# Self-attention scores of head pairs: two 64-row matmuls against one matmul over 128 zero-padded rows

## The edit

Before, the two heads of a pair are two matmuls with 64 rows each, on row halves 0 to 63 and 64 to 127, issued alternately into two banks. After, K is kept once for each head of the pair with the other head's 64 rows set to zero, and one matmul over all 128 rows, against the unsplit Q of the pair, gives the scores of one head; banks are filled one after another. The number of matmuls (96 for a half, 256 columns each) is the same. GpSimd zeroes the unused rows, ACT and DVE write K in two instructions of 64 rows where they wrote it in one of 128, and the order in which the banks map to heads changes with the loops.

```diff
-        KT_hi = sb(EARLY + 32768, "KT_hi", [P, HP, T], FR)
-        KT_lo = sb(EARLY + 49152, "KT_lo", [P, HP, T], FR)
+        KT_hi = sb(EARLY + 32768, "KT_hi", [P, HP, 2, T], FR)
+        KT_lo = sb(EARLY + 49152, "KT_lo", [P, HP, 2, T], FR)
...
             pool.wait_ge(sem("ln_done"), 2)
             pool.wait_ge(sem("sw_lo"), 2)
+            for h in range(2):
+                rows = slice(64 * h, 64 * h + 64)
+                nc.gpsimd.memset(f32(KT_hi[rows, :, 1 - h, :]), 0.0).then_inc(sem("kt_zeroed"), 1)
+                nc.gpsimd.memset(f32(KT_lo[rows, :, 1 - h, :]), 0.0).then_inc(sem("kt_zeroed"), 1)
+            pool.wait_ge(sem("kt_zeroed"), 4)
...
             def k_hi_of(half, j):
                 use = USE_K[half] + j
                 act.wait_ge(sem("b_made"), use + 1)
-                nc.scalar.copy(KT_hi[:, j, :], use_bank(use)).then_inc(sem("b_hi"), 1)
+                for h in range(2):
+                    rows = slice(64 * h, 64 * h + 64)
+                    ins = nc.scalar.copy(KT_hi[rows, j, h, :], use_bank(use)[rows, :])
+                ins.then_inc(sem("b_hi"), 1)
...
             for j in range(HP):
                 q_hi_of(0, j)
+            act.wait_ge(sem("kt_zeroed"), 4)
...
             def k_lo_of(half, j):
                 dve.wait_ge(sem("b_hi"), 2 * HP * half + HP + j + 1)
-                nc.vector.tensor_tensor(KT_lo[:, j, :], use_bank(USE_K[half] + j), f32(KT_hi[:, j, :]),
-                                        ALU.subtract).then_inc(sem("b_done"), 1)
+                for h in range(2):
+                    rows = slice(64 * h, 64 * h + 64)
+                    ins = nc.vector.tensor_tensor(KT_lo[rows, j, h, :], use_bank(USE_K[half] + j)[rows, :],
+                                                  f32(KT_hi[rows, j, h, :]), ALU.subtract)
+                ins.then_inc(sem("b_done"), 1)
...
-                        out=SC[rows, g0:g0 + 2, :], in0=blocks[rows, 0:4:3, 64 * h:64 * h + 64],
+                        out=SC[rows, 2 * i:2 * i + 2, :], in0=blocks[rows, 0:4:3, 64 * h:64 * h + 64],
...
-            def score_banks(half, i):
-
-                j = i // 4
+            def score_bank(half, i):
+                n, w = i // 2, i % 2
+                j, h = n // 2, n % 2
                 if i % 4 == 0:
                     pe.wait_ge(sem("b_done"), USE_K[half] + j + 1)
-                banks = [take(s_use(half, i + h)) for h in range(2)]
-                _, w = score_place(i)
+                out_bank = take(s_use(half, i))
                 window = slice(2 * w * P, 2 * (w + 1) * P)
                 for r in range(2):
-                    keys = slice((2 * w + r) * P, (2 * w + r + 1) * P)
-                    at = slice(2 * P * r, 2 * P * (r + 1))
-                    for n, (K, Q) in enumerate(((KT_hi, QT_hi), (KT_hi, QT_lo), (KT_lo, QT_hi))):
-                        for h in range(2):
-                            rows = slice(64 * h, 64 * h + 64)
-                            ins = nc.tensor.matmul(banks[h][:, at], K[rows, j, keys], Q[rows, j, window],
-                                                   start=(n == 0), stop=(n == 2))
-                            if n == 2 and r == 1:
-                                ins.then_inc(sem("b_made"), 1)
+                    g = 2 * w + r
+                    keys = slice(g * P, (g + 1) * P)
+                    ins = three(pe, out_bank[:, 2 * P * r:2 * P * (r + 1)],
+                                [((KT_hi[:, j, h, keys], KT_lo[:, j, h, keys]),
+                                  (QT_hi[:, j, window], QT_lo[:, j, window]))])
+                ins.then_inc(sem("b_made"), 1)
...
-            for i in range(0, S_BANKS, 2):
-                score_banks(0, i)
+            for i in range(S_BANKS):
+                score_bank(0, i)
```

More of the change, by code:

```diff
@@ L846, in s_use @@
             return USE_S[half] + i + (HP if half == 1 and i >= S_EARLY else 0)
-        def score_place(i):
-            return 2 * (i // 4) + i % 2, i // 2 % 2
         def use_bank(use):
@@ L1297, in scores_of @@
                 dve.wait_ge(sem("b_made"), use + 1)
-                n, w = score_place(i)
-                g0 = n * TT + 2 * w
                 blocks = use_bank(use).rearrange("p (a c) -> p a c", c=2 * SD)
@@ L1454, in tensor_heads @@
             values(0)
-            for i in range(0, S_EARLY, 2):
-                score_banks(1, i)
+            for i in range(S_EARLY):
+                score_bank(1, i)
             turn_values(0)
-            for i in range(S_EARLY, S_BANKS, 2):
-                score_banks(1, i)
+            for i in range(S_EARLY, S_BANKS):
+                score_bank(1, i)
             values(1)
```

## The program it belongs to

```python
x = x + _L0_xattn_ref(_layernorm(x), ctx_1024, ...)
x = x + _L0_attn_ref(_layernorm(x), L0_attn_WQ, L0_attn_WK, L0_attn_WV_down, L0_attn_WV_up)
x = x + _L0_ffn_ref(_layernorm(x), ...)

def _L0_attn_ref(inputs, WQ, WK, WV_down, WV_up):      # x here: 8 x 64 x 512, d = 64
    Q = jnp.einsum('bse,ned->nbsd', inputs, WQ)
    K = jnp.einsum('bse,ned->nbsd', inputs, WK)
    scores = jnp.einsum('nbsd,nbSd->nbsS', K, Q) / jnp.sqrt(jnp.float32(d))
    scores = jnp.triu(scores)
    scores = jnp.where(scores == 0, jnp.finfo(jnp.float32).min, scores)
    attn = jax.nn.softmax(scores, axis=-1)
    inp_down = jnp.einsum('bse,ned->nbsd', inputs, WV_down)
    v_down = jnp.einsum('nbss,nbsd->nbsd', attn, inp_down)
    V = jnp.einsum('nbsd,nde->nbse', v_down, WV_up)
    return inputs + jnp.mean(V, axis=0)
```

## Where the time went without the edit

| what | value |
|---|---|
| median of 3 runs | 1432.51 us (1432.14 to 1433.56) |
| the profiled execution: time, span | 1433.56 us, 1431.5 us |
| granted TensorE clock, mean | 0.974 |
| PE busy | 1331.0 us (93%) |
| DVE busy | 937.2 us (65%) |
| ACT busy | 759.0 us (53%) |
| GpSimd (POOL) busy | 101.6 us (7%) |
| chain that ended last: PE, DVE, issue, DMA | 70%, 14%, 6%, 5% of the span |

### Profiler output for the unedited kernel

One profiled execution on the slowest core, in us unless ns is written; L12 is line 12 of the kernel. 1 busy time (PEld: TensorE's weight loads), 2 busy tenths in 40 slices (PEclk: granted clock), 3 DMA queues, 4 the chain that ended last, 5 costly groups with the idle time before them and its releaser, 6 DMA issues.

```text
span 1431.5 us, 21997 instructions
## 1 busy us (share of the span) xinstructions
PE 1331.0 (93%) x7407; PEld 1151.9 (80%) x7408; DVE 937.2 (65%) x1498; ACT 759.0 (53%) x1320; POOL 101.6 (7%) x75
## 2 busy tenths in 40 slices
PE   5999999999999999999999999956898799999995
PEld 4888888899889889888898889845777577878774
DVE  3666666667567666666666666648489836578772
ACT  3455565566556555555555555533332526578770
POOL 0000000000000000000000000063243120000001
PEclk9999999999999999999999999977899899999997
DMA  5121011110101112112101110570548357399983
GB/s 191 55 71 49 27 44 44 33 44 22 52 19 50 29 33 59 29 29 60 33 26 44 44 33 16 105 176 16 106 122 305 130 198 257 133 338 343 341 284 96
DMA packets 129443, 146.15 MB, mean 102 GB/s; under 512 B 66408, under 2 KB 69864, under 8 KB 129392
## 3 DMA queue, kind: packets, MB, share of 16 engines
q1 hardware_dynamic: 128128, 141.49, 32.1%
q0 software_dynamic: 1280, 4.20, 0.9%
HBM read 125.02 MB, written 20.12 MB: 101 GB/s over the span
## 4 chain that ended last, share of the span: by engine, by line
PE 70%; DVE 14%; issue 6%; DMA 5%; ACT 4%; SPq 1%; DVEq 0%; POOL 0%; ACTq 0%; POOLq 0%
PE ps_scores L151 12%; PE ps_scores L153 12%; PE ps_scores L152 12%; PE ps_out L779 6%; PE ps_turn L767 5%; PE ps_scores L756 5%; PE ps_turn L665 2%; DVE stat L621 2%; PE ps_scores L2009 2%; PE ps_scores L2007 2%; PE ps_scores L2008 2%; DMA wu_raw<-in_L_ffn_W_dram 2%; DMA b1rows<-b_parts 2%; DVE Ks L531 2%; DVE wu_lo L1903 1%
## 5 line engine op out<-in xcount | busy, mean ns | idle before, releaser
L531 DVE SCALAR_TENSOR_TENSOR Ks<-ps_scores,bkc,Ks 64x384 fp32r<-64x384 f32 (+2 forms) x254 | 160.5, 632 | 147.9 <-ACT Ks L415 144.8
L151 PE MATMUL ps_scores<-cT_hi,Wkv_hi 128*128 128x384 f32 (+2 forms) x508 | 184.6, 363 | 6.4 <-DVE Wkv_lo L553 6.4
L493 ACT ACTIVATE Pr<-ps_scores,stat 128x705 f32<-128x705 f32 (+1 forms) x128 | 119.6, 934 | 115.5 <-DVE stat L621 115.5
L153 PE MATMUL ps_scores<-cT_hi,Wkv_lo 128*128 128x384 f32 (+2 forms) x508 | 175.4, 345 | 0.0
L152 PE MATMUL ps_scores<-cT_lo,Wkv_hi 128*128 128x384 f32 (+2 forms) x508 | 175.0, 344 | 0.0
L415 ACT ACTIVATE Ks<-ps_scores,bkc 64x384 fp32r<-64x384 f32 (+2 forms) x254 | 149.6, 589 | 43.0 <-PE ps_scores L153 41.2
L151 PE MATMUL ps_scores<-Wkv_hi,cT_hi 128*128 128x512 f32 (+1 forms) x412 | 170.6, 414 | 0.5 <-DVE Ks L531 0.5
L480 ACT CAST PT<-ps_turn 128x512 fp32r<-128x512 f32 (+2 forms) x256 | 110.2, 483 | 110.4 <-PE ps_turn L767 109.6
L537 DVE TENSOR_TENSOR Vs<-ps_scores,Vs 128x512 fp32r<-128x512 f32 (+1 forms) x103 | 71.2, 691 | 148.9 <-ACT Vs L419 148.3
L153 PE MATMUL ps_scores<-Wkv_hi,cT_lo 128*128 128x512 f32 (+1 forms) x412 | 162.4, 394 | 0.0
L152 PE MATMUL ps_scores<-Wkv_lo,cT_hi 128*128 128x512 f32 (+1 forms) x412 | 161.8, 393 | 0.0
(11 more groups left out here) (355 smaller groups left out, 2455.0 us busy)
## 6 DMA issues: line engine op xcount, KB each, us to landing
wu_raw<-in_L_ffn_W_dram SPq DMA_DIRECT2D x64, 1024.0 KB, 7.5
raw<-in_ctx_dram SPq DMA_DIRECT2D x16, 768.0 KB, 4.6
raw<-in_ctx_dram SPq DMA_DIRECT2D x8, 1024.0 KB, 5.3
raw<-in_ctx_dram SPq DMA_DIRECT2D x8, 512.0 KB
sorted_x<-zeros SPq DMA_DIRECT2D x1, 4096.0 KB, 15.1
sorted_out<-zeros SPq DMA_DIRECT2D x1, 4096.0 KB, 25.6
o_heads<-U SPq DMA_DIRECT2D x56, 64.0 KB, 1.7
oA<-o_heads SPq DMA_DIRECT2D x8, 448.0 KB, 9.4
```

The source lines that it names most:

```text
L151: nc.tensor.matmul(out_ap, sh, mh, start=(i == 0), stop=False)
L153: last = nc.tensor.matmul(out_ap, sl, mh, start=False, stop=(i == len(pairs) - 1))
L493: nc.scalar.activation(Pr[:, i % 2, 0:VALID[c]], S_cols(c, 0, VALID[c]), ACT.Exp, bias=stat[:, 0, c, i:i + 1], accum_out=stat[:, 1, c, i:i ...
L531: ins = nc.vector.scalar_tensor_tensor(out=Ks[c][64:128, j, o:o + wide], in0=acc[64 * h:64 * h + 64, 0:wide], scalar=bkc[:, j:j + 1], in1= ...
```

## On the chip

New time over old: 1.0070, so slower.

The changed kernel took 1444.37 us (median; 1438.57 to 1444.81), beside 1432.33 us for the kernel before on the same chip. The ratio is 1.0070, with a 95% interval of 1.0053 to 1.0087: slower by about 10.0 us (1432.33 x 0.0070), where 5.5 us had been forecast. The two medians lie 12.0 us apart, inside the interval.

The account below looks back on a forecast made before the run. It took VectorE to bound the score stage before and TensorE after; in half 1 TensorE's path (5.3 us) and VectorE's (5.4 us) meet, later stages pass the delay on: +5.5 us, 1438.0 us, range 1434.5 to 1442.0.

Parts of the forecast that it names:

- the score stage of half 0 (the first 8 heads) loses 4.0 us, all of which reaches half 1: Score stage, half 0: 96 full-row matmuls take 11.3 us against 7.3, so TensorE leaves 4.0 us later and stays busy.
- the last score of half 1 is masked and stored 1.4 us later relative to the half's start: Half 1, VectorE's path: last score masked about 1.4 us later, as VectorE was already near its own pace.
- VectorE's path to `vd`: Half 1: VectorE's path gives 4.0 + 1.4 = 5.4 us, meeting TensorE's 4.0 + 4.0 - 2.7 = 5.3 us.
- the split copies of K hide in gaps, and the zeroing costs some tenths in the layer norm: K copies: ScalarE and VectorE about 0.6 us more per pair, inside gaps; zeroing may slow layer norm by tenths, in range.
- later stages pass the delay on: Stages after the attention: they start from TensorE's end and pass the delay on, sum +5.5 us.
- The rival: Expert stage: early weight transfers take the delay back, about 1433 us; chances given: within 0.2% 0.09, faster 0.03.
- the prediction's sum: Whole kernel: +5.5 us, giving 1438.0 us.

## Looking back

### Why the prediction was right in direction and wrong in size

The prediction was 1438.0 us, between 1434.5 and 1442.0, and slower with a chance of 0.88. The kernel was slower, but by about 10.0 us (ratio 1.0070, 1.0053 to 1.0087), and its 1444.37 us lie above the range.

**The main cause.** The change gives up the overlap of two matmuls. Two 64-row matmuls on different row halves run at the same time, a pair every 0.12 us; a matmul over 128 rows has the array to itself, one every 0.12 us. With nothing but the full-row matmuls put into the old kernel (no zeros, no split copies; each score then the sum of both heads) it took 1441.99 us beside 1431.06, 10.9 us more (ratio 1.0076, 1.0055 to 1.0097), as much as the whole change cost. In the traces of the change the loss of the overlap is 4.20 us in the scores of the first 8 heads and 1.44 us up to the softmax of the second 8, and 2.58 us more through a collision of VectorE and GpSimd that it makes. The Trainium skill, page "TensorEngine Tiling (Array Packing)", section "Key Properties", says that different tiles of the array can load weights and multiply in parallel. The trace agrees: pairs start together every 0.12 us.

**Step: the score stage of half 0 (the first 8 heads) loses 4.0 us, all of which reaches half 1. Right.** The stage went from 7.32 to 11.52 us, 4.20 more, and the stretch from there to the first score of half 1 gave back only 0.19 us.

**Step: the last score of half 1 is masked and stored 1.4 us later relative to the half's start. Right.** The mask instruction behind it starts 14.78 us after the first score matmul of the half, before 13.34: 1.44 more.

**Step: VectorE's path to `vd`, the weighted values that TensorE needs after the softmax, then gives 4.0 + 1.4 us, and TensorE's wait for `vd`, 2.7 us before, vanishes. Wrong, and this is the step that failed.** It took the softmax of half 1 as fixed. Its first instruction, the mask, went from 1.55 to 4.13 us, because GpSimd's subtraction of a weight block ran over it, and `vd` came 2.58 us later still, so that TensorE's wait was 3.06 us and not nothing. A chain that the prediction did not follow leads there: TensorE turns the values of half 0 behind 12 score banks, ScalarE copies them, then copies the last weight block, and that releases GpSimd's subtraction of 4.6 us. This chain moved with TensorE by 4.03 us in half 1, VectorE's own by 1.44. So the subtraction slid 4.03 - 1.44 = 2.59 us further over the mask, which is what the softmax lost. The kernel before had the edge of this collision in plain sight: GpSimd's subtraction ended at 1088.79, 0.46 us behind the mask's start at 1088.33.

Two runs show that the collision costs, and a third that it was the change that made it. With ScalarE's weight copy moved ahead, so that GpSimd was done long before, the changed kernel had a mask of 1.23 us and took 1438.06 us (1.0038, 1.0022 to 1.0054), 5.4 us above the kernel before, about the 5.5 us of the prediction's sum, which had no collision in it; and TensorE no longer waited for `vd`, as forecast. That this matches so well is in part luck, as behind `vd` 1.10 us were lost that the sum did not have (19.55 us to the last addition into `x_sum`, 18.45 before). With GpSimd's subtraction held back in the old kernel, that kernel took 1439.73 us (1.0060, 1.0042 to 1.0077). The weight copy moved ahead in the old kernel changed nothing (1.0008, 0.9993 to 1.0023).

The delay is a full stop, not sharing: in the changed kernel GpSimd ended at 1094.25 (1089.64 + 4.61) and the mask at 1095.35, 1.1 us behind it, about its length alone. The same 1.1 us stand between the two ends in every trace in which GpSimd began first and the two overlapped, however long the overlap: the mask took 1.52, 1.55, 1.80, 4.13 and 4.15 us. The Trainium skill, page "SBUF — State Buffer", section "Who interferes with whom", says that VectorE and GpSimd share a pair of SBUF ports as an exclusive lock held for a whole instruction, and that a tensor_scalar in a two-port mode and an instruction with two SBUF inputs both contend for it. The trace agrees for both kinds: the mask of 1.23 us took 4.13, and the addition of 2.29 us took 6.59 where GpSimd had begun first.

**Step: the split copies of K hide in gaps, and the zeroing costs some tenths in the layer norm. Right as far as the runs can tell, but only in this kernel.** The layer-norm instruction took 0.91 us in place of 0.55, and the full-row matmuls without zeroing and split copies cost as much as the whole change did, within intervals of 2 to 3 us either way. VectorE's part of a split copy took 1.39 us in place of 0.69, about the 0.6 us forecast. With the matmuls still paired, the padded layout and its copies cost 3.6 us (ratio 1.0025, 1.0006 to 1.0044). The trace shows 1.42 of them in the score stage of half 0 (8.74 against 7.32 us): VectorE sets that stage and starts it later. Another 1.67 lie behind TensorE's wait for `vd`, at a lower clock (see what stays open). With full-row matmuls TensorE sets the stage, which took 11.52 us with and without the split copies, so there the late start costs nothing.

**Step: later stages pass the delay on. Right.** The rival was that the expert stage takes it back, as its weight transfers run ahead. From the last addition into `x_sum` to the end it was 308.74 us before and 309.53 after, so it gave nothing back.

**What stays open.** 1.64 us of the 10.05 in the traces came behind the wait for `vd`, so that the forecast's shortfall of about 4.6 us is more than the collision's 2.58. The granted clock there was 0.68 from 1112 to 1116 us in the changed kernel; around the end of the same wait in the kernel before, from 1106 to 1110 us, it was 1.00. Windows of 4 us of the changed kernel and of the kernel before; the columns are length, PE, PEld, DVE, ACT and POOL busy, the granted clock, the DMA share and GB/s:

```profile
1112.00:1116.00 4.00, 3.68 (x19) 3.46 (x20) 4.00 (x5) 2.64 (x7) 2.85 (x7) 0.68 0.72 191
```

```profile
1106.00:1110.00 4.00, 3.15 (x22) 2.94 (x23) 4.00 (x5) 2.23 (x5) 2.84 (x7) 1.00 0.82 271
```

A longer wait does not explain this by itself. With the padded layout alone the wait was 2.7 us, as in the kernel before, and the clock fell (0.57 from 1107 to 1111 us); with the 64-row matmuls issued one bank after another the wait was 3.0 us, and it stayed at 1.00. It fell behind the 6.7 us wait too. Nor is the clock the only thing that lengthens this stretch: in the changed kernel with the weight copy moved ahead it stayed at 1.00, and the stretch still took 19.55 us, where ScalarE waited 2.73 us for a weight transfer (0.23 us in the kernel before). One trace of each kernel can't tell how often it falls, so this part is not shown to be an effect of the change.

### What to carry to other kernels

Work with half the rows is not half wasted if its pair runs beside it: before merging two row halves into one padded matmul, look whether their starts coincide. When an engine gets slower, follow also what it releases on other engines. A subtraction on GpSimd that is on no critical path can slide over a VectorE instruction that is. Where the two already overlap, the cost is the difference of the two shifts (here 4.03 - 1.44 us); moving the weight copy ahead of the work that made it late took it away.

### What the runs showed of the hardware that was not expected

- Matmuls on different row halves overlap without being alternated in the program: with all six of one bank issued ahead of all six of the next, the score stage of the first 8 heads took 7.24 us against 7.32. Starts then stand out of program order, by row half. The Trainium skill, page "TensorE: Matmul & The Clock Gate", section "What overlaps and what doesn't", says that matmuls start and end strictly in program order. In this trace the fourth bank's first matmul starts at 1038.07, ahead of the third bank's fourth at 1038.08, though it was issued behind it, and the fifth bank's first (1038.44) starts ahead of the fourth bank's fifth (1038.54). The measurement decides; only starts are read here, as ends are modelled.
- Whichever of the two began first decided which instruction paid. With GpSimd's subtraction held back in the old kernel the mask began first, by 0.04 us: it kept its 1.23 us, GpSimd's subtraction took 5.65 us in place of 4.6, and the addition behind the mask took 6.59 us in place of 2.29, so the softmax lost 3.97 us. In the changed kernel GpSimd began 1.58 us ahead: the mask took 4.13 us and the addition its 2.29 us, and the softmax lost 2.58 us. Both losses are against a softmax in which the mask already took 1.55 us.
